# Parameter vectors as rows turned on TensorE, the filter chain and weight loads on other queues, pointwise sums with the input tile outermost

## What was changed

The eight parameter vectors are read as four contiguous rows of 128 each into a 32x128 tile, turned by one TensorE transpose into PSUM and copied to `par`. The filter scratch and the loads of the taps move from SyncE's queue to ScalarE's; there the two `proj_w1` weights are issued after the third tile of `x` and ahead of the depthwise weights, the taps and the pointwise weights, which were issued third. The filter products on VectorE move from behind the depthwise convolution to ahead of it. TensorE runs `proj_w1(0)` and `proj_w1(2)` whole. `pointwise` loops over the input tile outermost and waits for GpSimd's tile only before the last of them.

```diff
--- before.py
+++ after.py
@@ -300,6 +300,7 @@
         fzero = x2[0:2, 1, HALF:HALF + FILT]
+        par_rows = x2[0:8 * CT, 2, 2 * P:3 * P]
...
@@ -315,7 +316,8 @@
-        par_load, row_load = sem("par_load"), sem("row_load")
+        par_load, dw_load, row_load = sem("par_load"), sem("dw_load"), sem("row_load")
+        zero_made, par_turned, par_ready = sem("zero_made"), sem("par_turned"), sem("par_ready")
...
@@ -480,22 +482,7 @@
-            sp.dma_start(filt_dram, fzero).then_inc(f_store, 16)
-            sp.wait_ge(f_store, 16)
-            for j, f in enumerate((up_f, down_f)):
-                sp.dma_start(filt_dram[j:j + 1, 16:16 + TAPS], row(f)).then_inc(f_store, 16)
-            sp.wait_ge(f_store, 48)
...
-            load_taps(frow, fcol, MR, MC)
             mix_bounce(0)
-            load_taps(strip_row, strip_col, SR, SC)
             agent_bounce(0, first=True)
...
@@ -593,14 +580,14 @@
                     carry(pool, 0)
 
 
+            pool.memset(fzero, 0.0).then_inc(zero_made, 1)
             pool.memset(ident[:], 0.0)
             pool.memset(gmean[:], 1.0 / GROUP)
             pool.memset(ones[:], 1.0)
             pool.memset(op_full, 1.0)
             for t in (m_bias, agg):
                 pool.memset(t[:], 0.0)
-            pool.memset(at_in, 0.0)
-            link(pool.memset(fzero, 0.0))
+            link(pool.memset(at_in, 0.0))
 
 
...
@@ -838,9 +825,20 @@
 
-            act.dma_start(tapw[:], dw_w.rearrange("(t p) k -> p t k", p=P)).then_inc(par_load, 16)
+            act.wait_ge(zero_made, 1)
+            act.dma_start(filt_dram, fzero).then_inc(f_store, 16)
             for j, v in enumerate((dw_b, bn_g, bn_b, bn_m, bn_v, pw_b, enh1_b, proj_b)):
-                act.dma_start(par[:, j, :], cols(v)).then_inc(par_load, 16)
+                act.dma_start(par_rows[CT * j:CT * j + CT, :], v.rearrange("(t p) -> t p", p=P)).then_inc(par_load, 16)
+            act.wait_ge(f_store, 16)
+            for j, f in enumerate((up_f, down_f)):
+                act.dma_start(filt_dram[j:j + 1, 16:16 + TAPS], row(f)).then_inc(f_store, 16)
+
+            def load_taps(row_of, col_of, rows, cols_):
+
+                for j in range(2):
+                    for dst, m, steps in ((row_of[j], rows, [[2, rows + EDGE], [0, cols_ + EDGE], [1, 2 * rows]]),
+                                          (col_of[j], cols_, [[0, rows + EDGE], [2, cols_ + EDGE], [1, 2 * cols_]])):
+                        act.dma_start(dst, bass.AP(tensor=filt_dram.tensor, offset=FILT * j + 18 - 2 * m, ap=steps)).then_inc(f_load, 16)
 
             def load(*weights):
                 for dst, src, loaded in weights:
@@ -848,8 +846,13 @@
 
 
 
-            act.wait_ge(x_loaded[CT - 1], 16)
-            load((pw_in, proj, p1_load), (p1_in, w1T, p1_load), (w_pwT, pwT, pw_load))
+            act.wait_ge(x_loaded[CT - 2], 16)
+            load((pw_in, proj, p1_load), (p1_in, w1T, p1_load))
+            act.dma_start(tapw[:], dw_w.rearrange("(t p) k -> p t k", p=P)).then_inc(dw_load, 16)
+            act.wait_ge(f_store, 48)
+            load_taps(frow, fcol, MR, MC)
+            load_taps(strip_row, strip_col, SR, SC)
+            load((w_pwT, pwT, pw_load))
             for t in range(CT):
                 norm_x(0, t)
             act.wait_ge(mix_loaded, 16)
@@ -1152,12 +1155,12 @@
                     .then_inc(g_low, 1)
 
 
-            dve.wait_ge(pool_setup, 1)
             for t in range(CT):
                 dve.wait_ge(x_loaded[t], 16)
                 for half in range(2):
                     ins = bn_stats(xin, t, half)
             link(ins)
+            dve.wait_ge(pool_setup, 1)
             a3 = pooled.rearrange("p t i j -> p t (i j)")
             done, rows_added = [0], [0]
@@ -1196,16 +1199,36 @@
-            dve.wait_ge(par_load, 16 * 9)
+            dve.wait_ge(par_turned, 1)
+            dve.tensor_copy(par[:].rearrange("p j t -> p (j t)"), psum[:, 6, 2 * P:2 * P + 8 * CT]).then_inc(par_ready, 1)
+            dve.wait_ge(par_ready, 1)
             link(dve.tensor_scalar(nv, par[:, 4, :], BN_EPS, None, ALU.add))
             rsqrt(nv, ny)
             link(dve.tensor_tensor(ny, ny, par[:, 1, :], ALU.mult))
             link(dve.tensor_tensor(nt1, par[:, 0, :], par[:, 3, :], ALU.subtract))
             link(dve.tensor_tensor(nt1, nt1, ny, ALU.mult))
             link(dve.tensor_tensor(tapb[:], nt1, par[:, 2, :], ALU.add))
+            dve.wait_ge(dw_load, 16)
             dve.tensor_tensor(tapw[:], tapw[:], ny.rearrange("p (t o) -> p t o", o=1).broadcast_to([P, CT, 9]),
                               ALU.mult).then_inc(v_tap, 1)
             dve.wait_ge(v_tap, 1)
+
+            dve.wait_ge(f_load, 16 * 8)
+            dve.wait_ge(strip_setup, 1)
+
+            def product(dst, row_of, col_of, rows, cols_, gain):
+                n = row_of.shape[0]
+                return dve.scalar_tensor_tensor(
+                    dst.rearrange("p (r s) -> p r s", r=2 * rows),
+                    row_of.rearrange("p (r o) -> p r o", o=1).broadcast_to([n, 2 * rows, 2 * cols_]), gain,
+                    col_of.rearrange("p (o s) -> p o s", o=1).broadcast_to([n, 2 * rows, 2 * cols_]), ALU.mult, ALU.mult)
+
+            for pair in range(2):
+                product(op_full[0:WIN_N, pair], frow[0], fcol[0], MR, MC, 4.0)
+                product(strip_full[0:SWIN_N, pair, 0:SPT_N], strip_row[0], strip_col[0], SR, SC, 4.0)
+            product(x2[0:WIN_N, 1, 0:PT_N], frow[1], fcol[1], MR, MC, ROOT2)
+            ins = product(strip_dn_full[:, 0:SPT_N], strip_row[1], strip_col[1], SR, SC, ROOT2)
+            ins.then_inc(v_op, 1)
 
 
...
@@ -1229,22 +1252,6 @@
 
-            dve.wait_ge(f_load, 16 * 8)
-            dve.wait_ge(strip_setup, 1)
-
...
-            ins.then_inc(v_op, 1)
             pwo_copy(0, 5, first=True)
             dve.wait_ge(v_op, 1)
 
@@ -1588,10 +1595,12 @@
 
                 pe.wait_ge(pw_load, 16 * (i + 1))
                 pe.wait_ge(conv_ready, i + 1)
-                for o in range(CT):
-                    for k in range(CT):
+                for k in range(CT):
+                    if i == 0 and k == CT - 1:
+                        pe.wait_ge(conv_last, 1)
+                    for o in range(CT):
                         ins = mm(psum[:, bank, AG * o:AG * o + AG], w_pwT[:, k, P * o:P * o + P],
-                                 conv[:, k].rearrange("p i j -> p (i j)"), k == 0, k == CT - 1)
+                                 conv[:, k].rearrange("p i j -> p (i j)"), (k, o) == (0, 0), k == CT - 1, skip_group_check=True)
                 ins.then_inc(pw_ready, 1)
 
             def turn_agents(i):
...
+            pe.wait_ge(par_load, 16 * 8)
+            pe.transpose(psum[:, 6, 2 * P:2 * P + 8 * CT], par_rows, ident[0:8 * CT, 0:8 * CT]).then_inc(par_turned, 1)
             group_stats(0, 4, range(CT), stat_ready, gstat_ready)
 
             def proj_w1(m, ks=range(CT)):
@@ -1626,23 +1637,20 @@
 
 
             pe.wait_ge(p1_load, 32)
-            proj_w1(0, (0,))
+            proj_w1(0)
             mix(0, 7)
-            proj_w1(0, range(1, CT))
             proj_w1(1)
-            pe.wait_ge(par_load, 16 * 9)
+            pe.wait_ge(par_ready, 1)
             for m in range(CT):
                 for k in range(CT):
                     ins = mm(psum[:, 6, m:m + 1], p1_in[:, k, P * m:P * m + P], par[:, 7, k:k + 1], k == 0, k == CT - 1)
             ins.then_inc(pe_b1, 1)
-            proj_w1(2, range(0, 2))
-            pe.wait_ge(conv_last, 1)
+            proj_w1(2)
             pointwise(0, 5)
             pe.wait_ge(v_b1, 1)
             pe.wait_ge(v_op, 1)
             pe.transpose(psum[:, 6, 0:WIN_N], x2[0:WIN_N, 1, 0:PT_N], ident[0:WIN_N, 0:WIN_N])
             pe.transpose(psum[:, 6, P:P + SWIN_N], strip_dn_full, ident[0:SWIN_N, 0:SWIN_N]).then_inc(pe_dn, 1)
-            proj_w1(2, range(2, CT))
             proj_w1(3)
 
             pe.wait_ge(w_p1_ready, 2)
```

## What the kernel has to compute

```python
# x: (16, 512, 32, 32); first layer, on _gn(x) = group normalised x
a = _adaptive_avg_pool(x, POOL)                      # 7 x 7 "agents" for each image
a = a.reshape(B, C, AGENT).transpose(0, 2, 1).reshape(B, C, POOL, POOL)
a = conv(a, dw_w, groups=C)                          # depthwise 3 x 3
a = (a + dw_b[None, :, None, None] - bn_mean[None, :, None, None]) * rsqrt(bn_var + EPS)[None, :, None, None]
a = relu(a * bn_gamma[None, :, None, None] + bn_beta[None, :, None, None])
a = conv(a, pw_w) + pw_b[None, :, None, None]        # pointwise, 512 x 512
agent_attn = softmax(einsum('bhad,bhnd->bhan', a, k) * scale)
agg = einsum('bhan,bhnd->bhad', agent_attn, v)
q_attn = softmax(einsum('bhnd,bhad->bhna', q, a) * scale)
x_out = tokens(einsum('bhna,bhad->bhnd', q_attn, agg)) @ proj_w.T + proj_b
x = x + relu(x_out @ enh1_w.T + enh1_b) @ enh2_w.T + enh2_b + x_out
# second layer, on _gn(x): upsample by 2 (12 taps), bias, leaky relu, clip, 12 taps and downsample by 2
y = upfirdn(x, up_filter, UP) + bias
y = clip(where(y >= 0, y, y * SLOPE) * GAIN)
x = x + upfirdn(y, down_filter, DOWN)
```

## Where the time went without the edit

| what | before |
|---|---|
| time, median of 3 runs | 577.39 us (575.83 to 584.6) |
| profiled execution, slowest core | span 573.9 us (cores 562.0 to 573.9) |
| TensorE busy | 507.3 us, 88% |
| VectorE busy | 364.9 us, 64% |
| ScalarE busy | 253.2 us, 44% |
| GpSimd busy | 223.2 us, 39% |
| last of `x` landed, first statistics of its tile | 13.33 us |
| first `proj_w1` matmul | 29.10 us |
| first `fold_agents` matmul | 63.41 us |

### Its profile

One profiled execution on the slowest core, in us unless ns is written; L12 is line 12 of the kernel. 1 busy time (PEld: TensorE's weight loads), 2 busy tenths in 40 slices (PEclk: granted clock), 3 DMA queues, 4 the chain that ended last, 5 costly groups with the idle time before them and its releaser, 6 DMA issues.

```text
span 573.9 us, 7958 instructions; the slowest of 8 cores (562.0 to 573.9 us)
## 1 busy us (share of the span) xinstructions
PE 507.3 (88%) x2954; PEld 439.1 (77%) x2954; DVE 364.9 (64%) x764; ACT 253.2 (44%) x447; POOL 223.2 (39%) x297
## 2 busy tenths in 40 slices
PE   0097979888899999788998999988999999999996
PEld 0054779877488887676998999977678888999996
DVE  3744348895532379989874657898432267576874
ACT  0310433283330036576683743364421026897673
POOL 4311064565251005554463405468242004774041
PEclk9996998999999999989997999999999999999998
DMA  6814552000100113001060110000110000010102
GB/s 163 193 46 153 139 183 73 2 0 22 35 21 32 47 37 111 2 1 38 5 194 0 52 39 1 0 2 1 42 35 5 1 1 1 2 38 0 38 1 75
DMA packets 21811, 26.23 MB, mean 46 GB/s; under 512 B 10280, under 2 KB 11032, under 8 KB 21772
## 3 DMA queue, kind: packets, MB, share of 16 engines
q1 hardware_dynamic: 12796, 17.29, 10.0%
q10 hardware_dynamic: 8976, 8.42, 5.4%
HBM read 19.14 MB, written 4.90 MB: 42 GB/s over the span
## 4 chain that ended last, share of the span: by engine, by line
PE 59%; DVE 20%; DMA 10%; ACT 2%; ACTq 2%; POOL 2%; issue 2%; SPq 1%; DVEq 0%; POOLq 0%
PE psum L1564 53%; PE psum L1839 5%; DMA reg_a<-in_w2T 3%; DMA reg_a<-in_w1T 3%; ACTq L843 2%; DVE reg_f_r L1433 2%; DMA x<-filter_scratch 2%; DVE reg_y L1476 2%; DVE reg_y L1119 2%; DVE reg_f_r L415 1%; DVE reg_a_r L1353 1%; DVE reg_a L1292 1%; DVE reg_y L1276 1%; DMA agent_scratch<-reg_m 1%; DVE reg_m_r L1353 1%
## 5 line engine op out<-in xcount | busy, mean ns | idle before, releaser
L797 POOL TENSOR_TENSOR reg_y<-reg_y 128x512 f32<-128x512 f32 x58 | 75.5, 1303 | 87.3 <-ACT reg_y L996 87.3
L1433 DVE TENSOR_TENSOR reg_f_r<-psum,reg_f_r 117x512 fp32r<-117x512 f32 x90 | 61.7, 687 | 45.7 <-ACT reg_f_r L814 45.4
L1564 PEld LDWEIGHTS psum<-op_dn,reg_y 128*128 128x128 f32 x512 | 67.7, 194 | 11.3 <-DVE reg_y L1476 6.2
L814 ACT ACTIVATE reg_f_r<-psum 117x512 fp32r<-117x512 f32 x90 | 53.6, 598 | 43.5 <-PE psum L1839 43.5
L1564 PE MATMUL psum<-op_dn,reg_y 128*128 128x117 f32 (+5 forms) x512 | 68.2, 276 | 3.1 <-DVE reg_y L1476 3.1
L1564 PE MATMUL psum<-reg_a_r,reg_f_r 128*128 128x392 f32 x264 | 64.7, 345 | 4.2 <-DVE reg_a_r L1353 2.8
L1564 PE MATMUL psum<-reg_f_r,op_up 119*128 119x512 f32 x192 | 61.5, 429 | 4.0 <-DVE reg_f_r L1433 3.9
L996 ACT ACTIVATE reg_y<-psum 128x512 f32<-128x512 f32 x90 | 53.6, 595 | 9.9 <-PE psum L1564 7.6
L1839 PE MATMUL psum<-ident,reg_a 128*117 128x128 f32 x360 | 56.8, 282 | 0.2
L1564 PEld LDWEIGHTS psum<-reg_a_r,reg_f_r 128*128 128x128 f32 x264 | 48.0, 189 | 5.7 <-issue 4.4
L1839 PEld LDWEIGHTS psum<-ident,reg_a 128*117 128x117 f32 x360 | 46.3, 185 | 1.6 <-DVE x L1448 1.0
(11 more groups left out here) (202 smaller groups left out, 1075.8 us busy)
## 6 DMA issues: line engine op xcount, KB each, us to landing
xin<-in_x SPq DMA_DIRECT2D x8, 512.0 KB, 5.1
reg_a<-in_x_turned SPq DMA_DIRECT2D x4, 1024.0 KB, 9.3
out<-x SPq DMA_DIRECT2D x16, 256.0 KB
reg_a<-in_proj ACTq DMA_DIRECT2D x1, 1024.0 KB, 10.0
reg_a<-in_w1T ACTq DMA_DIRECT2D x1, 1024.0 KB, 14.5
reg_y<-in_pwT ACTq DMA_DIRECT2D x1, 1024.0 KB, 17.3
w_k<-in_wk ACTq DMA_DIRECT2D x1, 1024.0 KB, 9.6
w_q<-in_wq ACTq DMA_DIRECT2D x1, 1024.0 KB, 13.6
```

The costliest lines, as they stand in the source:

```text
L797: pool.tensor_tensor(y, y, up_fifth[:, s % 2, :], ALU.add).then_inc(y_sum, 1)
L814: return act.activation(out_, in_, ACT.Copy, scale=scale)
L1433: dve.tensor_tensor(win_lo[0:WIN_N, s % 2, :], psum[0:WIN_N, 4 + s % 2, :], win_hi[0:WIN_N, s % 2, :].bitcast(F32), ALU.subtract).then_inc ...
L1564: return pe.matmul(out_, lhsT, rhs, start=start, stop=stop, **kw)
```

## Measured

Change in run time: +0.47%.

| what | before | after |
|---|---|---|
| time, median of 20 runs each | 577.05 us | 579.37 us |
| after / before | | 1.0047 (95% interval 1.0028 to 1.0066) |
| profiled execution, slowest core | 573.9 us | 579.0 us |
| spans of the eight cores, mean | 568.0 us | 572.2 us |
| DMA packets in all | 21811 | 17651 |

The change made the kernel slower by about half a per cent. The median of before is that of 20 runs here, not of the 3 shown above. A few disturbed runs are left out of the ratio.

What follows compares the result with a forecast made beforehand. One chain in the start, from the `proj_w1` weights through both DRAM trips to `fold_agents`, was taken as the bound. Gains of 7, 1.4, 2 and 0.5 us sum to 10.9, less 1.5: net 9.4, 568.0 us (563 to 574, 8 in 10).

Steps and rivals of the forecast that it cites:

- The earlier weights and pooled agents: Start, up to `mix`: w1T lands near 18, `mix` runs near 23 to 25 instead of near 31; 7 us gained.
- The first trip of the mixed agents to DRAM: Between `mix` and the depthwise taps: named in the bounding chain as going through DRAM, with no change of length in the sum.
- Starting `pointwise` on three input tiles: Start of `pointwise`: its first three input tiles begin when VectorE is done, at 45.29 and not 46.70; 1.4 us gained.
- The filter products ahead of the convolution: Copy behind `pointwise`: held by the taps until 53.60 though matmuls ended at 51.34; moving the products ahead gains 2 us.
- The second trip: DRAM trip before `fold_agents`: starts earlier by the gains before it, and `proj_w1` no longer fills it whole; 0.5 us gained.
- the shift of `fold_agents`: End of the start chain: nothing after 63.41 us is changed, so the gain is the shift of that instant.
- the clock: TensorE before `pointwise` and `fold_agents`: more idling lowers its clock; 1.5 us taken back from the gain.
- its strongest rival: Before the convolution: taps queue behind 2 MB of weights, conv starts at 43 not 40, 580 us; no separate chance given.

## Review

### Why the prediction was wrong

The main cause of the measured outcome is the eight loads of the filter taps, moved ahead of the first agents' trip through DRAM: they crawl through the DMA engines, the pointwise weights are kept back behind them, and the agents' store waits for both. The prediction left that trip out of its sum, so it was forecast to keep its length. It took 13.9 us in the mean of eight cores, 4.4 before. With the reads of the same loads taken from rows 2 KB apart in another tensor, and nothing else changed, it took 2.1 us and the kernel 569.79 us, against 579.37. With the tap loads and the filter products put back where they stood before, the trip took 2.4 us and the kernel 574.31 us.

The forecast was 568.0 us, a net gain of 9.4; the kernel became 0.47% slower, 2.7 us of 577.05. Point by point:

- The earlier weights and pooled agents were forecast to bring 7 us. They brought 5.4: the store was issued at 28.1 and not at 33.5. The mechanism was right, the size was not. The weights of `proj_w1` were in use at 20.5 rather than 18, a whole first block of that product, 5.65 us on core 3, now stands between them and `mix`, the turn of the pooled agents on TensorE, and the pooled agents themselves were ready only 1.3 us earlier (24.5, 25.8 before).
- The first trip of the mixed agents to DRAM was not in the sum at all, and this is the step that failed. It lengthened by 9.5 us. Of these some 4.4 are there even with the pointwise weights issued ahead of the taps (8.8 us against 4.4), and 5.1 more go with those weights being held behind the taps and landing together with the store (13.9 against 8.8). All other steps up to `fold_agents`, the product on which everything of the first image waits, together brought 7.6 us.
- Starting `pointwise` on three input tiles was forecast at 1.4 us and brought 1.4: from the start of the convolution to `pointwise` it was 6.7 us before and 5.3 after.
- The filter products ahead of the convolution were forecast to bring 2 us, read from core 6, where the copy behind `pointwise` waited some 2.2 us for them. That core was no measure of the others: before the change only cores 1, 5 and 6 had such a wait (4.1, 0.3 and 2.2 us), and over the eight it was 0.8 us. It did go, since the taps were used at 38.0 and the convolution started at 44.8, but `pointwise` itself became 0.9 us longer, so that from its start to the second store it took 7.4 us before and 7.5 after. TensorE had been idle for 7.8, 13.0 and 9.0 us on cores 0, 3 and 6 and ran `pointwise` at a granted clock of 0.50, which is 1.2 GHz, in 7.03 us on all eight cores. Before, cores took 4.4 to 7.1 us, 6.1 in the mean. With the taps read from the spread rows it came straight from `proj_w1` and took 3.67 us on every core.
- The second trip was forecast 0.5 us shorter; from its store to `fold_agents` it was 8.65 us before and 7.57 after.
- The gain was taken as the shift of `fold_agents`, with 1.5 us off for the clock. Behind that instant the cores took 2.3 us longer in the mean. As less of `proj_w1` is left to run during the second trip, TensorE waited for it on seven cores, up to 3.2 us, where before it had waited on one, 1.2 us. The first 32 matmuls of `fold_agents` took 5.42 and 7.01 us on cores 3 and 5, the two slowest, and 3.80 on the other six: 0.4 us in the mean over before.

The sum of what was measured is -5.4 + 9.5 - 1.4 + 0.1 - 1.1, and 0.1 for the load back: 1.8 us, against 1.9 read directly at `fold_agents` (65.16 against 63.23). The mean span grew by 4.2 us; the other 2.3 us came behind `fold_agents`. Some 0.4 of them are its first matmuls at a lower clock, another 0.8 are an event in the second image that is shown below, and the rest was not traced.

The prediction named as its strongest rival that the taps, queued behind 2 MB of weights, would hold the products and so the convolution: 43 rather than 40, 580 us. The tap loads were the right suspects, but that its number came near the 579.37 us is luck, as the path was another. The taps were used at 38.0 in the mean and the convolution started at 44.8, so the products were done before the agents were back; what the taps held up was a store on the other engine's queue. It was given too little weight because the taps were costed as a wait of their reader and not as a load on the DMA engines that others share.

That separate queues are no protection is what the Trainium skill says too, in "DMA: Bandwidth & Descriptors", section "Queues, rings and completion order": a DMA engine takes packets in turn from the queues of both issuing engines, and the write that signals completion lands only after every earlier write of that engine, whatever its queue. The trace agrees: on core 3 of the changed kernel the pointwise weights landed at 43.8 and the store, from another queue, at 43.96.

The same page, in "Why small descriptors are slow (HBM only)", prices small transfers by a fixed overhead for each packet. The runs show that this does not explain the difference here: with packets of equal size and, but for 16 in 17651, equal number, the store's trip took 13.9 us or 2.1 us, by where they read.

### What to carry to other kernels

A load that moves few bytes can still occupy the DMA engines for longer than a megabyte does: look for stretches at a few GB/s while transfers are outstanding, and keep short trips on the critical path out of them, on whatever queue they are issued. Before work is moved to "free" time on another queue, ask what else is in flight there, and give every DMA trip on the path a length after the change, not the one it had. Many overlapping reads of one small table in DRAM are a suspect, and reads from spread places are worth trying in their stead. Here the reads from spread rows fetched other numbers than the taps, so a kernel that keeps the right taps in such rows, and what it costs to write them there, was not measured. And a wait that is read from one core, the slowest, should be looked up on the others before it enters a sum.

### What the runs showed of the hardware

**Overlapping reads of a few hundred bytes.** The eight loads of the filter taps, some 900 packets of 32 to 64 bytes and 41 KB in all, read one scratch of 352 bytes in DRAM and moved 1 to 5 GB/s. Four of them alone landed 11.8 us behind the last issue in the kernel before, and 11.0 us behind it where the loads were put back. The same packets from rows 2 KB apart in another tensor were issued by 19.9 us on core 7; the DMA engines moved 11 GB/s from 21 to 22 us and 379 GB/s from 24 to 25, when the pointwise weights behind them came through. From the first 352 bytes of that other tensor, the store's trip behind them took 3.7 to 13.6 us by core, 7.2 in the mean.

**A short stall costs more in clock than in waiting.** From the first matmul of `fold_agents` to the end the cores took 504.8 us in the mean before and 507.1 after. Part of the difference, 0.8 us in the mean, is one event in the second image's agents, which met cores 5 and 6 of the profiled execution before and 1, 3 and 7 after. On core 3 after, GpSimd waited 3.4 us for the reload of the second image's agents, its later sum kept VectorE and then TensorE, which waited 2.1 us, and this followed (core 3: stretch and its length in us, busy us and instructions of PE, PEld, DVE, ACT and POOL, granted clock, DMA share, GB/s):

```profile
300.00:305.00 5.00, 5.00 (x40) 4.70 (x39) 3.99 (x7) 4.26 (x8) 4.29 (x10) 1.00 0.43 161
305.00:310.00 5.00, 3.27 (x24) 2.67 (x22) 3.04 (x5) 3.32 (x6) 4.76 (x7) 1.00 0.00 0
310.00:315.00 5.00, 4.59 (x27) 4.59 (x28) 2.48 (x5) 0.00 (x0) 0.07 (x1) 0.67 0.00 0
315.00:320.00 5.00, 5.00 (x22) 4.79 (x22) 0.34 (x1) 0.60 (x1) 0.00 (x0) 0.50 0.00 0
320.00:325.00 5.00, 5.00 (x31) 4.67 (x30) 1.99 (x5) 4.35 (x7) 1.93 (x2) 0.81 0.15 31
```

TensorE is busy for 4.59, 5.00 and 5.00 of the 5 us in the last three stretches, but at 0.67, 0.50 and 0.81 of its clock. From the issue of the second image's mixed-agent store to that of its last agent load, cores that met this took 33 to 35 us, the others 29 to 30. As the time is that of the slowest core, one such core may be enough to give back up to 5 us, by an estimate from these spans. Why it meets some cores and not others was not tried.
